# A five-layer kernel on eight cores: Wo and Wff multiplied once, parts spilled one by one, and the orders of stage one drawn up anew

### Which function is being tuned?

```python
def L0_ffn(x, Wq, Wk, Wv, Wo, Wff):            # 16 heads of 8 dims, full softmax over 512
    q, k, v = heads(x @ Wq), heads(x @ Wk), heads(x @ Wv)
    attn = softmax(einsum('bqd,bkd->bkq', q, k) / sqrt(128), axis=-1)   # over the queries
    z = merge(einsum('bkq,bkv->bqv', attn, v))
    z = l2_normalize(z @ Wo)                    # z / max(|z|, 1e-12)
    z = l2_normalize(z @ Wff)
    return gelu(z)
# L0_attn: causal softmax attention, 16 heads, biases in all projections
# L1_ffn:  three linears, input and weights rounded to FP4 in blocks of 16, silu gate
# L1_attn: layer norms, linear attention, MLP
x = x + 0.5 * L0_ffn(layernorm(x))
x = x + L0_attn(layernorm(x))
x = x + 0.5 * L0_ffn(layernorm(x))              # stage one ends here
x = x + 0.5 * L1_ffn(layernorm(x))
x = x + L1_attn(x)
x = x + 0.5 * L1_ffn(layernorm(x))
```

### What does the change do?

1. Wo @ Wff is computed once at the start (`ww`). Both norms are then read from two products of the same input, `u @ Wo` and `u @ (Wo @ Wff)`, through `bn_stats`; the copy of z, its turn (`zT`) and the scaling between the norms go. Gelu and the update of x go by tile.
2. Each part of q and k is written to DRAM when it is ready; the stack is filled in two chunks (4 and 12 heads) in place of three (4, 4, 8), with waits of its own for q and k.
3. The pads move from GpSimd to ScalarE (one) and VectorE (three). The weights' rounding is cut into ten steps.
4. All five orders of stage one are written anew.
5. A half of heads is taken by heads first, then by blocks of keys.

```diff
-STACK_HEADS = ((0, 4), (4, 8), (8, 16))
-STACK_OF = (0, 1, 2, 2)
+STACK_HEADS = ((0, 4), (4, 16))
+STACK_OF = (0, 1, 1, 1)
 STAGE1_SP = """
-    f_spill:0 f_stack:0.0-2 minus:0 f_spill:1 f_stack:1.0-2 ...
+    loads:0 biases:0 spill_k:0.0 spill_q:0.0 minus:0 spill_k:0.1 spill_q:0.1 spill_k:0.2 spill_q:0.2 stack_k:0.0
+    stack_q:0.0 spill_k:1.0 stack_q:0.1 spill_k:1.1-2 spill_q:1.0-2 stack_k:0.1 stack_k:1.0-1 stack_q:1.0-1
 STAGE1_POOL = """
-    zeros:0 constants:0 scale:0 pad:0 split_k:0 split_q:0 scale:1 pad:1 split_q:1 split_k:1 values:0.0-7
+    constants:0 zeros:0 scale:0 scale:1 split_k:0 split_q:0 split_k:1 split_q:1 values:0.0-7
 STAGE1_DVE = """
-    f_stats:0.0 f_apply:0 f_stats:1.0 f_q:0 f_k:0 w4_quantise:0.0 a_weights:0 f_apply:1 w4_copy:0.0 f_q:1 f_k:1
-    f_max:0.0-10 ...
+    pad:0.0 f_permute:0 f_stats:0.0-3 pad:0.1 variance:0 w4_quantise:0.0 f_apply:0 w4_quantise:0.1 f_stats:1.0-3
+    w4_quantise:0.2 variance:1 w4_quantise:0.3 pad:0.2 f_k:0 f_q:0 f_apply:1 w4_quantise:0.4 a_weights:0
+    w4_quantise:0.5-6 f_k:1 f_q:1 w4_quantise:0.7 f_max:0.0-10 f_invert:0.0 f_max:0.11-14 w4_quantise:0.8
+    f_max:0.15-17 ... f_max:0.27-30 w4_quantise:0.9 ... f_max:0.58-63 w4_copy:0.0-2 f_max:1.0 ...
-    ... f_max:3.51-58 f_invert:3.6 f_max:3.59-63 f_invert:3.7 f_x:2.0 q_stats:0 wo:3 q_apply:0 scales_x:0 ff:3
-    round_x:0 f_x:3.0
+    ... norms:2 f_max:3.11-15 f_x:2.0-3 q_stats:0 f_max:3.16-17 q_apply:0 f_invert:3.1 scales_x:0 f_max:3.18-26
+    ... f_max:3.39-41 round_x:0 ... f_max:3.62-63 f_invert:3.7 wo:3 ff:3 norms:3 f_x:3.0-3
 STAGE1_ACT = """
-    ... f_exps:3.13-63 gelu:2 f_u:3 zT:3 gelu:3 q_xT:0
+    ... f_exps:3.5-11 gelu:2 f_exps:3.12-45 q_xT:0 f_exps:3.46-63 f_u:3 gelu:3
 STAGE1_PE = """
-    f_xT:0 f_q:0 f_k:0 f_v:0 a_weights:0 w4:0.0-2 f_xT:1 f_q:1 f_k:1 f_v:1 f_scores:0.0-14 ...
+    ww:0.0-1 f_xT:0 a_weights:0 f_k:0 f_q:0 f_v:0 f_xT:1 f_k:1 f_q:1 f_v:1 f_scores:0.0-14 ... w4:0.0-2 f_scores:1.0-5
-    ... f_av:3.13-15 wo:3 zT:3 ff:3 q_xT:0
+    ... f_scores:3.43-47 f_av:3.8 q_xT:0 f_scores:3.48-49 ... f_av:3.12-15 wo:3 ff:3
...
+            def spill(p, w, j):
+                sp.wait_ge((part1, part2, part3)[j][w], p + 1)
+                for copy in range(COPIES[w][j]):
+                    sp.dma_start(scratch[w][BATCH_OF[p], j + PARTS * copy], parts[w][:, j, :]).then_inc(spilled[w][j], 16)
...
-            def pad(b):
-                pool.wait_ge(xn_done, NT)
-                for t in (qs[b], ks[b]):
-                    pool.memset(t[:, :, :].bitcast(U32), 0).then_inc(padded, 1)
...
+            act.activation(ks[0][:, :, :].rearrange("p h t -> p (h t)").bitcast(F32), neg_half[:, 0:1].broadcast_to([P, H * SEQ // 2]),
+                           ACT.Copy, scale=0.0).then_inc(padded[0], 1)
...
+            def pad(i):
+                t, b = ((qs[0], 0), (ks[1], 1), (qs[1], 1))[i]
+                dve.memset(t[:, :, :].rearrange("p h t -> p (h t)").bitcast(F32), 0.0).then_inc(padded[b], 1)
...
             def f_gelu(n):
                 for t in range(NT):
-                    last = act.activation(f_gelu_z[:, t, :], f_z2[:, t, :], ACT.Gelu, scale=f_rn[:, 1, t:t + 1])
-                last.then_inc(f_gelu_done, 1)
+                    act.activation(f_gelu_z[:, t, :], bank("ff", n)[:, t * D:(t + 1) * D], ACT.Gelu,
+                                   scale=f_rn[:, t:t + 1]).then_inc(f_gelu_done, 1)
...
+            def f_z_stats(n, i):
+                dve.wait_ge((f_wo_pe, f_ff_pe)[i], n + 1)
+                for t in range(NT):
+                    dve.bn_stats(f_zbn[:, i, t, :], bank(("wo", "ff")[i], n)[:, t * D:(t + 1) * D]).then_inc(f_zstats_done, 1)
+            def f_norms(n):
+                for i in range(2):
+                    for t in range(NT):
+                        dve.bn_aggr(f_zmv[:, i, t, :], f_zbn[:, i, t, :]).then_inc(f_zmv_done, 1)
...
+                dve.tensor_tensor(f_ssq[:, :, :], f_zmv[:, :, :, 0], f_zmv[:, :, :, 0], ALU.mult).then_inc(f_msq_done, 1)
+                dve.tensor_tensor(f_ssq[:, :, :], f_ssq[:, :, :], f_zmv[:, :, :, 1], ALU.add).then_inc(f_ssq_done, 1)
+                dve.tensor_scalar(f_bound[:, 0, :], f_ssq[:, 0, :], float(D), EPS_L2 * EPS_L2, ALU.mult,
+                                  ALU.max).then_inc(f_bound_done, 1)
+                dve.tensor_scalar(f_bound[:, 1, :], f_ssq[:, 1, :], float(D), None, ALU.mult).then_inc(f_bound_done, 1)
+                dve.scalar_tensor_tensor(out=f_norm[:, :], in0=f_bound[:, 0, :], scalar=EPS_L2 * EPS_L2 * WW_SCALE * WW_SCALE,
+                                         in1=f_bound[:, 1, :], op0=ALU.mult, op1=ALU.max).then_inc(f_norm_done, 1)
...
-            def f_turn_z(n):
-                dst = take("zT", n, 0, f_zT_done, n + 1)
-                pe.wait_ge(f_z_done[0], n + 1)
-                turn(dst, lambda t: f_z[:, t, :], f_zT_pe)
...
             def f_project_ff(n):
-                pe.wait_ge(f_zT_done, n + 1)
-                project_tokens(dst, f_zT, f_wff[:, :], f_ff_pe)
+                pe.wait_ge(f_u_done, n + 1)
+                project_tokens(dst, f_u, f_ww[:, :], f_ff_pe)
```

More of the change, by code:

```diff
@@ L29 @@
 PARTS = 3
+SROWS = PARTS * PARTS * DH
 MROW = P - PARTS
@@ L89 @@
+    values:3.0 norm:2 q_scale:0 values:3.1 divide_x:0 values:3.2-3 scale_x:0 values:3.4-7 norm:3
 """
 STAGE1_ACT = """
[L91 to L98, removed]
+    woT:0 ww:0.0 xT:0 f_k:0 f_q:0 f_v:0 xT:1 f_k:1 f_q:1 f_v:1 f_exps:0.0-63 f_exps:1.0-3 f_u:0 f_exps:1.4-11 gelu:0
@@ L104 @@
[L104 to L108, removed]
@@ L117 @@
+    f_max:3.51-61 f_invert:3.6 f_max:3.62-63 f_invert:3.7 wo:3 ff:3 norms:3 f_x:3.0-3
 """
 STAGE1_PE = """
[L119 to L122, removed]
@@ L365, in attention_layers @@
         a_v_done, a_max_pe, a_max_done = sem("a_v_done"), sem("a_max_pe"), sem("a_max_done")
-        padded = sem("padded")
+        padded = [sem(f"padded{i}") for i in range(NB)]
         a_mp1, a_mp2, a_mp3, a_mp4 = (sem(f"a_{name}") for name in ("mpart1", "mrest_done", "mpart2", "mpart3"))
@@ L401, in _ @@
                 sp.dma_start(f_wraw[:, i, :], w).then_inc(f_loaded, 16)
-            w4_load(sp, w4, *fp4_weights)
-            sp.dma_start(f_wff[:, :], wff_in).then_inc(f_wo_loaded, 16)
-            for j in range(HG):
-                sp.dma_start(f_wo[j * NG * DH:(j + 1) * NG * DH, :],
-                              wo_in.rearrange("(g j d) e -> j g d e", g=NG, j=HG)[j]).then_inc(f_wo_loaded, 16)
-            with nc.allow_non_contiguous_dma(reason="a bias, one value per partition"):
-                for b, src in ((a_bq, inb[0:D]), (a_bk, inb[D:2 * D])):
-                    sp.dma_start(b[:, :], src.rearrange("(h d o) -> d h o", d=DH, o=1)).then_inc(a_loaded, 16)
@@ new lines, in bias_loads @@
+            def bias_loads():
+                with nc.allow_non_contiguous_dma(reason="a bias, one value per partition"):
+                    for b, src in ((a_bq, inb[0:D]), (a_bk, inb[D:2 * D])):
+                        sp.dma_start(b[:, :], src.rearrange("(h d o) -> d h o", d=DH, o=1)).then_inc(a_loaded, 16)
+                sp.dma_start(a_bv[:, :], inb[2 * D:3 * D].partition_broadcast(P)).then_inc(a_loaded, 16)
+                sp.dma_start(a_bo[:, :], outb.partition_broadcast(P)).then_inc(a_loaded, 16)
@@ L432, in stack @@
-            def stack(layer, n, p, c):
-                b = n % NB
-                if c == 0:
-                    for w in "qk":
-                        sp.wait_ge(spilled[w], SPILLED[w] * (p + 1))
-                    if layer == "f" and n < NB:
-                        sp.wait_ge(padded, 2 * (n + 1))
-                    if layer == "a":
-                        sp.wait_ge(f_sc_pe, 64 * (n + 1))
-                    elif n >= NB:
-                        sp.wait_ge(a_sc_pe, NG * EXPS * (b + 1))
+            def spill(p, w, j):
+                sp.wait_ge((part1, part2, part3)[j][w], p + 1)
+                for copy in range(COPIES[w][j]):
+                    sp.dma_start(scratch[w][BATCH_OF[p], j + PARTS * copy], parts[w][:, j, :]).then_inc(spilled[w][j], 16)
@@ L444, in stack @@
+            def stack(p, w, c):
+                layer, n, b = LAYER_OF[p], INDEX_OF[p], BATCH_OF[p]
+                for j in range(PARTS):
+                    sp.wait_ge(spilled[w][j], 16 * COPIES[w][j] * (p + 1))
+                if p < NB:
+                    sp.wait_ge(padded[b], PADS)
+                if layer == "a":
+                    sp.wait_ge(f_sc_pe, 64 * (n + 1))
+                elif n >= NB:
+                    sp.wait_ge(a_sc_pe, NG * EXPS * (b + 1))
                 first, end = STACK_HEADS[c]
@@ L445, in stack @@
                 for v in range(PARTS):
-                    rows = slice(v, v + PITCH * (PARTS * DH - 1) + 1, PITCH)
-                    for operand, src in ((ks[b], scr_k[b]), (qs[b], scr_q[b, v:v + PARTS])):
-                        sp.dma_start(operand[rows, first:end, :].rearrange("p h t -> p (h t)"),
```

(112 more changed lines are left out.)

354 lines of the change are left out of this document (183 added, 171 removed).

### What does the profiler show before the change?

One profiled execution on the slowest core, in us unless ns is written; L12 is line 12 of the kernel. 1 busy time (PEld: TensorE's weight loads), 2 busy tenths in 40 slices (PEclk: granted clock), 3 DMA queues, 4 the chain that ended last, 5 costly groups with the idle time before them and its releaser, 6 DMA issues. The chain is left out here.

```text
span 514.3 us, 6835 instructions; the slowest of 8 cores (509.9 to 514.3 us)
## 1 busy us (share of the span) xinstructions
PE 372.1 (72%) x2023; PEld 165.0 (32%) x2023; DVE 413.7 (80%) x928; ACT 310.8 (60%) x797; POOL 176.0 (34%) x244
## 2 busy tenths in 40 slices
...
GB/s 114 103 116 161 140 46 1 2 1 82 140 46 4 75 84 112 3 84 134 52 0 106 163 1 1 2 0 16 46 2 1 0 0 0 0 3 0 0 1 41
DMA packets 18158, 24.19 MB, mean 47 GB/s; under 512 B 3751, under 2 KB 15402, under 8 KB 17258
## 3 DMA queue, kind: packets, MB, share of 16 engines
...
...
## 5 line engine op out<-in xcount | busy, mean ns | idle before, releaser
L603 ACT ACTIVATE exps<-ring,f_negmax 128x512 f32<-128x512 f32 x256 | 173.0, 784 | 15.3 <-DVE f_negmax L792 14.0
L792 DVE TENSOR_REDUCE f_negmax<-ring 128x1 f32<-128x512 f32 x256 | 157.0, 676 | 15.4 <-PE ring L988 15.2
L988 PE MATMUL ring<-qs,ks 125*128 125x512 bf16 x256 | 85.8, 399 | 29.5 <-ACT exps L603 26.9
L603 ACT ACTIVATION_READ_ACCUMULATOR exps<-ring,f_negmax 128x1 f32 x256 | 77.9, 304 | 0.0
L999 PE MATMUL f_av<-exps,f_vs 128*32 128x512 f32 x512 | 67.5, 624 | 5.7 <-POOL f_vs L524 5.7
L524 POOL TENSOR_TENSOR f_vs<-f_v,f_inv 128x64 f32<-128x64 f32 x32 | 9.4, 294 | 141.8 <-DVE f_inv L799 141.8
L988 PEld LDWEIGHTS ring<-qs,ks 125*128 125x128 bf16 x256 | 21.7, 97 | 109.2 <-ACT exps L603 96.3
L878 DVE TENSOR_REDUCE a_mx<-ring 128x1 f32<-128x384 f32 (+3 forms) x88 | 50.0, 630 | 7.2 <-PE ring L1017 7.0
L1015 PE MATMUL ring<-ks,qs 125*128 125x128 bf16 (+3 forms) x128 | 29.5, 312 | 3.5 <-DMA qs<-scratch_q 1.9
L1636 ACT ACTIVATE s_hm<-s_hm,s_minus_magic 128x352 f32<-128x352 f32 x16 | 9.4, 589 | 27.1 <-DVE s_hm L1766 26.9
L1943 PE MATMUL s_hT<-ident,s_hq 128*128 128x128 f32 (+1 forms) x48 | 11.2, 359 | 16.1 <-ACT s_hqT L1645 8.7
...
## 6 DMA issues: line engine op xcount, KB each, us to landing
...
```

The costliest lines, as they stand in the source:

```text
L603: act.activation(pt[q % NBUF][:, j, i * SEQ:(i + 1) * SEQ], bank("f_scores", n, r), ACT.Exp, bias=f_negmax[:, r % 16:r % 16 + 1], accum_ou ...
L792: dve.tensor_reduce(f_negmax[:, r % 16:r % 16 + 1], bank("f_scores", n, r), AX.X, ALU.max, negate=True).then_inc(f_max_done, 1)
L988: pe.matmul(dst, ks[b][0:MROW, h, kb * P:(kb + 1) * P], qs[b][0:MROW, h, :], start=True, stop=True).then_inc(f_sc_pe, 1)
```

### What were the times without the change?

| | us |
|---|---|
| median of 3 runs | 515.1 (513.82 to 522.53) |
| profiled execution: time, span of the slowest core | 516.32, 514.3 |
| VectorE busy in the span | 413.7 (80%) |
| TensorE busy | 372.1 (72%) |
| ScalarE busy | 310.8 (60%) |
| GpSimd busy | 176.0 (34%) |
| mean granted TensorE clock, core 3 | 0.857 |

### What happened to the run time?

Run time went up by 0.77%.

The changed kernel takes 520.63 us (median of 20 runs, 517.94 to 530.43) against 515.15 for the kernel before (20 runs). The ratio is 1.0077, 95% interval 1.0056 to 1.0098. It is slower, by some 4 us, where 15 us of gain were forecast.

A forecast was written before the change was run, and what follows sets the result against it. The prediction took VectorE's rounding and the pads to hold the first maximum, TensorE the attention layer, and left stage two's 162 us unchanged. Terms: 12 - 3 + 1 + 5 = 15 us gained, so 500 us, range 487 to 510.

The forecast's parts named there:

- the start: Stage one up to the first maximum: from 41.90 us to near 30, stack first requested near 22; 12 us gained.
- The case that it gave as the strongest on the other side: Stack's second chunk lands after the sixteenth score tile, VectorE's added work costs; first maximum gains nothing, last loop loses 5: 519 us.
- the pads are on engines that are free: Before the first maximum: pads moved off GpSimd no longer delay rounding or the stack's request; part of 12 us gained.
- VectorE's postponed rounding: About 4 us of VectorE work delayed into loops that leave it little room; 3 us charged.
- The middle: Attention layer, held by TensorE at 24.02 us busy of 25: new orders gain 5 us.
- The end: After the last exponential, 16.9 us become about 11, gain 6; rounding and table loads in the last loop cost 5; net 1.

### Why was the prediction wrong?

The forecast was 500 us, the kernel took 520.6. The forecast named the mechanisms, but three of its sizes were wrong, above all that of the start. The case that it gave as the strongest on the other side, 519 us, is near what came, and in part by luck: its late chunk is what the runs showed, but with a start that gains nothing and the forecast's other terms it comes to 509, and 519 has no sum behind it. Sizes of stretches below are medians over the eight cores of the profiled executions.

**Main cause of the outcome.** Two stack transfers (the loads of the interleaved queries and keys) came too late for the matmuls that read them. With the keys' second chunk of the first stack asked for ahead of the second pass's spills, the undisturbed cores (median span of those at a granted clock of 0.845 or above) took 511.1 us instead of 515.7; with the last item's pass made eight score tiles earlier, 512.2; with both, 507.2. The kernel before stands at 511.3 by the same measure. So 8.5 us were lost by two places in the written orders, and without them the change would have gained 4.1 us, or 0.8%, not the 15 that were forecast.

**The start was to gain 12 us; it gained 5.1, and the first item gave it back.** This is the term that was furthest off. The forecast put the stack's first request near 22 us and the first maximum near 30, because "the pads are on engines that are free". The request came at 30.46 and the first maximum at 37.94. Two steps failed. First, in the kernel before it was not the stack that held the first scores: TensorE waited 16.45 us for VectorE's rounding, then made the second pass, and started the scores without a wait for the stack. Nor did the pads hold the request at 26.89: the first batch's pads had ended at 16.71, and the last thing that the queue waited for was the landing of the queries' spill. The change took the rounding out of the way, and the stack became the limit, asked for 3.6 us later than before. Second, VectorE is not free at the start: its memset of 3.47 us at 18.19 stood ahead of the keys' rest, whose input was ready at 19.59, and two transfers that write rows of minus one into `ks` and wait for the pads stood on the queue between the spills. (The memset at 9.11, ahead of the first variance, delayed nothing on this way: ScalarE began the keys' first part at 18.99, and at 19.36 and 18.91 in runs without that memset.) With both late transfers moved ahead, the second batch's pads on ScalarE and those rows behind the second stack, the stack is asked for at 26.47 and the first maximum comes at 34.01, still 4 us behind the forecast.

What was right is that GpSimd's memsets held VectorE up: the same rounding step takes 0.73 us and took 6.17. By the Trainium skill, SBUF — State Buffer, "Who interferes with whom", a VectorE instruction in a mode that uses both port pairs contends with GpSimd for the shared pair, and the one that issues second is blocked for the whole instruction of the other. The trace before agrees: the step started at 22.69 and ended at 28.86, just behind GpSimd's last memset, which ran from 24.75 to 28.26.

**3 us were charged for VectorE's postponed rounding; the first item lost 5.2.** 4.3 of them lie in exponentials 8 to 16, where TensorE waits for the second chunk; asked for earlier, those eight take 5.9 us instead of 10.6. The forecast named this way, but as the unlikely one. It had the order of the queue before it: the chunk stands behind the spills of a pass whose tiles are needed some 45 us later.

**The middle was to gain 5 us.** The attention layer gained 1.7. And the item behind it, of which the forecast had no term, lost 4.0, of which 3.0 are the pause at its end: the projections of the last pass stood eight tiles too late, and the exponentials of the two items started 3.6 us apart instead of 0.7. The step that failed is that new orders were given a gain without asking of each transfer when its first reader comes.

**The end was to gain 6 us in the tail and lose 5 in the last loop.** The tail gained 5.8 (17.5 to 11.6) and the loop lost 6.4 (46.6 to 53.0), so this step held within 2 us, with the sign of its net turned. With the gelu and stage two's rounding behind the last exponential again the loop took 47.7 us and the tail 17.1, and the kernel 520.49 us: level. This part of the change is a trade at par. A switch from exponentials to gelu and back cost 3.8 us of ScalarE, two loads of 1.28 and 1.14 of gelu. By the Trainium skill, ScalarE: Activation LUTs, "What ACT_TABLE_LOAD costs", a load is about 1283 ns, plus a drain of about 1380 ns for each switch. The row agrees with the load and does not show the drain: the loads begin 0.02 us behind the work before them.

That stage two, which the change leaves alone, was 2.5 us shorter in the profiled slowest core comes from comparing two cores: core 3 of the kernel before took 161.9 us there and its seven others 157.2 to 158.5; by the medians stage two took 1.0 us longer, and why stays open. Open too are the other 1.0 us that item 2 lost, and the 1.1 us of the last loop that stay with the tail put back. TensorE's granted clock, 0.93 to 1.00 from 300 to 325 us on the cores of the kernel before and 0.80 to 0.86 on those of the changed one, may have a part in the loops; no run tried it alone.
